# One score pair moved between the halves of a unit's transposes, and row-sum transposes moved behind the score pairs

**Trace summary.** How to read it: one execution, slowest core, us unless ns; L and a number is a source line. 1 busy time by engine, 2 the same in 40 slices (tenths; PEclk the granted TensorE clock), 3 DMA queues, 4 the chain that set the end, 5 groups by cost and what they waited for, 6 DMA issues and landing times.

```text
span 228.2 us, 4802 instructions; the slowest of 8 cores (225.2 to 228.2 us)
## 1 busy us (share of the span) xinstructions
PE 219.8 (96%) x1804; PEld 174.1 (76%) x1804; DVE 174.8 (77%) x320; ACT 156.8 (69%) x279; POOL 77.5 (34%) x97
## 2 busy tenths in 40 slices
PE   6999999999999999999999999999999999999991
PEld 5798889988999888786677676767677677666780
DVE  0287992588716768999798898898897997986864
ACT  2454895058830419999979889889889888876600
POOL 8100582178512905036032121220310320570352
PEclk9999999999999999999999999999999999999999
DMA  5898990000044241961110110100101100010012
GB/s 131 216 255 273 279 297 27 0 1 0 3 108 102 70 115 40 212 153 50 46 37 0 37 36 8 52 12 19 54 3 28 44 0 3 0 46 3 3 46 93
DMA packets 14214, 16.56 MB, mean 73 GB/s; under 512 B 2928, under 2 KB 10608, under 8 KB 14192
## 3 DMA queue, kind: packets, MB, share of 16 engines
q1 hardware_dynamic: 14000, 16.00, 25.9%
q10 hardware_dynamic: 192, 0.26, 0.4%
HBM read 8.39 MB, written 1.05 MB: 41 GB/s over the span
## 4 chain that ended last, share of the span: by engine, by line
PE 87%; ACT 5%; DMA 3%; DVE 2%; issue 1%; SPq 0%; POOLq 0%; POOL 0%; DVEq 0%
PE PS L855 25%; PE PS L642 23%; PE PS L871 12%; PE PS L820 12%; PE PS L759 3%; PE PS L678 3%; PE PS L695 2%; ACT nr L1091 2%; DMA pt<-in_L_gnn_Wk 2%; PE PS L891 2%; PE PS L655 2%; ACT pt L1123 1%; PE PS L905 1%; DMA KS<-k 1%; PE PS L742 1%; PE PS L720 1%
## 5 line engine op out<-in xcount | busy, mean ns | idle before, releaser
L1297 DVE CUSTOM_DVE_ANT_0 nr<-PS,negmask 128x1024 f32<-128x1024 f32 x48 | 57.6, 1220 | 8.1 <-PE PS L820 7.3
L1091 ACT ACTIVATE nr<-nr,least 128x1024 f32<-128x1024 f32 x48 | 55.1, 1148 | 4.9 <-DVE least L1297 4.8
L855 PEld LDWEIGHTS PS<-ident,nr 128*128 128x128 f32 x384 | 41.5, 141 | 14.9 <-issue 11.3
L855 PE MATMUL PS<-ident,nr 128*128 128x128 f32 x384 | 50.7, 279 | 0.9 <-ACT nr L1091 0.5
L1123 ACT ACTIVATE pt<-PS 128x512 f32<-128x512 f32 x64 | 38.1, 596 | 15.5 <-PE PS L855 15.2
L1384 DVE COPY pt<-PS 128x512 f32<-128x512 f32 x56 | 38.5, 691 | 4.9 <-PE PS L855 4.8
L820 PE MATMUL PS<-KS,QS 128*128 128x512 f32 x128 | 39.3, 419 | 0.2
L575 POOL TENSOR_TENSOR rrow<-rowsum,minus 128x8 f32<-128x8 f32 (+1 forms) x8 | 12.5, 1562 | 59.9 <-ACT xs L1091 59.9
L871 PE MATMUL PS<-pt,vs 128*32 128x256 f32 x448 | 30.2, 385 | 0.0
L820 PEld LDWEIGHTS PS<-KS,QS 128*128 128x128 f32 x128 | 21.2, 189 | 3.5 <-DVE least L1297 0.9
L642 PE MATMUL PS<-v0h,rel 128*128 128x256 f32 x128 | 23.8, 284 | 0.0
(11 more groups left out here) (121 smaller groups left out, 308.1 us busy)
## 6 DMA issues: line engine op xcount, KB each, us to landing
negmask<-in_adj SPq DMA_DIRECT2D x4, 1024.0 KB, 14.2
KS<-k SPq DMA_DIRECT2D x16, 128.0 KB
QS<-QO SPq DMA_DIRECT2D x48, 32.0 KB, 1.9
KS<-k SPq DMA_DIRECT2D x20, 64.0 KB, 2.0
xTin<-in_xT SPq DMA_DIRECT2D x4, 256.0 KB, 5.2
xs<-in_x SPq DMA_DIRECT2D x1, 1024.0 KB, 13.1
QS<-qlo SPq DMA_DIRECT2D x24, 32.0 KB, 1.9
out<-x SPq DMA_DIRECT2D x3, 256.0 KB, 2.2
```

The source lines that it names most:

```text
L855: last = nc.tensor.transpose(PS[:, to, i * P:(i + 1) * P], ring[u % NRING][:, t * P:(t + 1) * P], ident[:])
L1091: act.activation(ring[u % NRING], ring[u % NRING], ACT.Exp, bias=least[:, u:u + 1], scale=-1.0, accum_out=rowsum[:, u:u + 1]).then_inc(pro ...
L1297: v.tensor_tensor_reduce(out=ring[u % NRING], in0=PS[:, k:k + 2].rearrange("p k n -> p (k n)"), in1=negmask[:, q0 // P + qi], scale=1.0, s ...
```

**Starting point.**

| what | value |
|---|---|
| time, median of 3 runs | 228.94 us (fastest 228.87) |
| the profiled execution's own time | 230.29 us |
| its span, slowest core (core 5) | 228.2 us |
| spans of all cores | 225.2 to 228.2 us |
| TensorE matmul busy | 219.8 us, 96% |
| VectorE busy | 174.8 us, 77% |
| ScalarE busy | 156.8 us, 69% |
| GpSimd busy | 77.5 us, 34% |
| chain that ended last | TensorE 87%, ScalarE 5%, DMA 3%, VectorE 2% |

**Reference program.**

```python
q = (x @ Wq + bq).reshape(b, n, H, HD)
k = (x @ Wk + bk).reshape(b, n, H, HD)
v = (x @ Wv + bv).reshape(b, n, H, HD)
scores = jnp.einsum('bqhd,bkhd->bhqk', q, k) / jnp.sqrt(jnp.float32(HD))
scores = scores + (1.0 - adj)[None, None, :, :] * -1000000000.0
attn = jax.nn.softmax(scores, axis=-1)
out = jnp.einsum('bhqk,bkhd->bqhd', attn, v).reshape(b, n, d)
return out @ Wo + bo
```

**Change tried.** On TensorE, in odd units up to 49, the first of the two score pairs now stands between the unit's two halves of transposes; with the two halves of the even unit ahead, that is between the third and fourth half of the pair. The second score pair stays behind the fourth half. On VectorE the mask and minimum of the first score pair moves ahead of the copy of the second half. The row-sum transposes move behind the scores of their unit, and ScalarE copies them out behind the next exponential, no longer ahead of it. No instruction is added or left out.

```diff
@@ -126,6 +126,11 @@
+def between_halves(u):
+
+    return u < RING_END and u % 2 == 1
@@ -843,18 +848,16 @@
                 else:
                     pe.wait_ge(pt_b, 1 + n + 1 - copied_by_act(n + 1))
 
-            def turn(u):
-
-                if u <= RING_END:
-                    pe.wait_ge(probs, u + 1)
-                for k, (kind, turned) in enumerate((("a", turned_a), ("b", turned_b))):
-                    to = piece_bank((kind, u))
-                    wait_copied(piece_in_front((kind, u), to))
-                    for i in range(TH):
-                        t = k * TH + i
-                        last = nc.tensor.transpose(PS[:, to, i * P:(i + 1) * P],
-                                                   ring[u % NRING][:, t * P:(t + 1) * P], ident[:])
-                    last.then_inc(turned, 1)
+            def turn_half(u, k):
+
+                kind, turned = (("a", turned_a), ("b", turned_b))[k]
+                to = piece_bank((kind, u))
+                wait_copied(piece_in_front((kind, u), to))
+                for i in range(TH):
+                    t = k * TH + i
+                    last = nc.tensor.transpose(PS[:, to, i * P:(i + 1) * P],
+                                               ring[u % NRING][:, t * P:(t + 1) * P], ident[:])
+                last.then_inc(turned, 1)
 
             def outputs(g, t):
 
@@ -949,14 +952,21 @@
             pe.wait_ge(raw_a, 1)
             for u in range(UNITS):
                 g, r = divmod(u, UPG)
-                turn(u)
+                behind = scores_behind(u)
+                if u <= RING_END:
+                    pe.wait_ge(probs, u + 1)
+                turn_half(u, 0)
+                if between_halves(u):
+                    score(behind[0])
+                    behind = behind[1:]
+                turn_half(u, 1)
+                if g >= LAST - 1 and r == 2:
+                    project_out(g - LAST + 1)
+
+                for n in behind:
+                    score(n)
                 if u < RING_END and r == SUMS_AT and g >= 1:
                     turn_rowsums(g - 1)
-                if g >= LAST - 1 and r == 2:
-                    project_out(g - LAST + 1)
-
-                for n in scores_behind(u):
-                    score(n)
                 if u in (1, 3, 5):
                     project_last(u // 2)
                 if g >= LAST - 1 and r == (3 if g == LAST else 4):
@@ -1128,10 +1138,10 @@
                     act.activation(pt[:, g % 2, j, TH:T, qi * P:(qi + 1) * P],
                                    PS[:, piece_bank(("b", u))].rearrange("p (t q) -> p t q", q=P), ACT.Copy) \
                         .then_inc(pt_c, 1)
+                if u + 2 < UNITS:
+                    exps(u + 2)
                 if u < RING_END and g >= 1 and r == SUMS_AT:
                     rowsums_out(g - 1)
-                if u + 2 < UNITS:
-                    exps(u + 2)
                 if g >= LAST - 1 and r == (3 if g == LAST else 6):
                     rowsums_out(g - 1)
             for qi in range(QT):
@@ -1379,13 +1389,17 @@
 
                     for head in range(HPG):
                         dve.wait_ge(ks_in[1][head], K_LOADS[1])
+                behind = masks_behind(u)
+                if between_halves(u):
+                    mask_scores(behind[0])
+                    behind = behind[1:]
                 if not act_copies_second(u):
                     dve.wait_ge(turned_b, u + 1)
                     v.tensor_copy(pt[:, g % 2, j, TH:T, qi * P:(qi + 1) * P],
                                   PS[:, piece_bank(("b", u))].rearrange("p (t q) -> p t q", q=P)).then_inc(pt_b, 1)
                 if r == 0 and 2 <= g < LAST:
                     group_out(g - 2)
-                for n in masks_behind(u):
+                for n in behind:
                     mask_scores(n)
                 if g == LAST and r == 5:
                     group_out(LAST - 1)
```

**Effect.** Faster: a run takes 0.82% less time than it did.

The changed kernel takes 227.28 us in the median; the ratio to the kernel before is 0.9918, with a 95% interval of 0.9900 to 0.9936. It is faster by 0.8%, about 1.9 us, where 0.44 us were forecast. The ratio compares fast executions alone: some others, six of 20 before and one of 20 after, took over 245 us, the one after with four cores at a granted clock of 0.82 to 0.87. The median span of a core went from about 226.6 to 224.4 us.

A forecast was written before the change was run, and what follows sets the result against it. TensorE was taken to bound the stage from 104 to 186 us. Row sums saving 0.75 us less 0.5 us for cuts gave about 0.25 us, perhaps a little more from the ramp: 228.94 to about 228.5 us, range 227.0 to 230.3.

The forecast's parts named there:

- The bound: From 104 to 186 us TensorE sets the pace, busy for all 82.00 us; VectorE has 74.06 and ScalarE 73.04 us of work.
- VectorE's earlier minimum: Starting the minimum about 0.5 us earlier helps only VectorE, which does not set the pace.
- the later copy of a second half: An odd unit's second copy waits behind a 1.22 us minimum; its bank is wanted about 2 us on, so no new wait.
- reason against more than 2%: A gain over 2% would need more idle TensorE time than the stage from 104 to 186 us has; chance 0.02.
- the price of the cut: Scores cut once more into the transposes of 25 pairs cost TensorE an estimated 0.02 us each, 0.5 us in all.
- The row sums: Two row-sum transposes take 0.22 us behind scores against 0.37 behind transposes: 0.15 us saved in five groups, 0.75 us.
- The strongest way to a slower kernel: Eight transposes behind scores cost 0.19 us more; 25 pairs cost 4.75 us less 0.75, ending near 232.9; slower by over 2%: 0.03.
- The ramp: Before 104 us, where TensorE idles for 0.86 us, a little more gain may come.

**Why the prediction had the direction and missed the size.**

**The main cause.** The kernel got faster because TensorE no longer waits for PSUM banks in its long stage. Three banks take the transposed pieces in turn, so the fourth half of a pair of units needs the bank of the first. Before, the weight loads of twelve transposes were through 1.29 us after the pair began, but ScalarE's copy of the first half ended only then or a little later, and the fourth half was late by 0.03 to 0.09 us in each pair; once in a group the row-sum transposes waited for VectorE's copy of the second half and took 0.15 us longer. On core 5 this adds up to 1.00 us over the 20 pairs of the stage and 0.77 us over its five groups; the cuts give a little of it back, at most 0.01 us each. A score pair of 0.47 us between the first half and the fourth covers both. Sixteen transposes went from 1.93 to 1.99 us down to 1.90, the row-sum transposes from 0.37 to 0.22, and the stage from 81.47 to 79.80 us. Two runs show it from opposite sides: with the copies of every second unit a quarter shorter from unit 16 on, and nothing moved, the old kernel's stage fell to 80.17 us, and the same shorter copies in the changed kernel left it at 79.79.

**The bound.** The prediction said that TensorE sets the pace of the stage, that VectorE's earlier minimum is worth nothing, and that the later copy of a second half causes no new wait. All three held: with VectorE's old order put back the stage took 79.79 us. Its reason against more than 2%, that the stage has no idle time of TensorE, held in size only: some 1.7 us of waits were hidden in the full matmul row.

**The step that failed: the price of the cut.** The prediction put 0.02 us of cost on each of 25 cuts, 0.5 us in all. The cost is at most 0.01 us a cut, by the four scores that took 0.93 us together and 0.94 in two pairs. What it lacked was the wait that the cut covers. It took the 1.94 us of sixteen transposes as work, because the matmul row was full, and it asked only whether the moved copy would cause a new wait, not whether an old one stood there. Its own rate of 0.11 us a transpose gives 0.44 us for the fourth half; the chain had 0.48 (1.94 less the 1.46 that the first three take in the changed kernel) or more. The trace of before held this too, in the chain of core 5 near the end, where eight transposes stand behind products as they do at the start of each pair:

```profile
186.04 1.02 PE PS L855 x8
```

With the 0.87 us that eight more took a little later, sixteen should take 1.89 us, and took 1.94. The term of 0.5 us of cost was a gain instead: made alone, the cut took the stage from 81.47 to 79.79 us, 1.68 us; the row sums moved alone give 0.76 us of that, and the cut behind them the other 0.91.

**The row sums: right size, wrong reason.** The forecast saving was 0.75 us for moving the row-sum transposes behind the scores, put down to what stands ahead of them. Moved alone they saved 0.76 us. But with the cut alone, and the row sums still directly behind transposes, they took 0.22 us too and the stage was 79.79 us. They had waited for a copy, and either half of the change covers that wait; the two savings do not add up. So the forecast of a small gain had its direction by luck: it came from a term that was right in size for a wrong reason, less a cost of the cut, which in fact gained.

**The strongest way to a slower kernel did not hold.** It feared that the switch from scores to transposes costs 0.19 us in each of 25 pairs, 4.75 us in all. It rested on eight transposes that took 1.06 us behind a score pair near the end of the kernel, against 0.87 elsewhere, and said itself that this might be a wait for a copy. It was: with the pair put one half earlier, eight transposes directly behind it took 0.87 us. The weight loads of before at the feared place, core 5:

```profile
196.13 0.42 PEld L855 LDWEIGHTS PS<-ident,xs 128*128 128x128 f32 x4 [0.22 <-ACT pt L1123]
...
196.75 0.42 PEld L855 LDWEIGHTS PS<-ident,xs 128*128 128x128 f32 x4 [0.20 <-DVE pt L1384]
```

Both halves there waited for a bank: the loads stood idle for 0.22 us up to ScalarE's copy and for 0.20 us up to VectorE's. From unit 50 on the kernel gives all first halves one bank and all second halves another, so a piece there follows the same half of the unit before, and not the third piece before it as in the long stage. This answer stood in the trace of before and would have shown the kind of wait that the change removes.

**The ramp.** A little was forecast from the stretch between the first scores and the first products, and 0.27 us came, from 21.90 to 21.63 us. It belongs to the cut on TensorE: with the row sums alone moved the ramp took 21.89 us, with the row sums in their old place and the cut 21.62, with the cut but VectorE's old order 21.62 as well. With the pair one half earlier it took 21.46. Which wait of the ramp went was not isolated.

The Trainium skill, in "Perfetto Trace Analysis", section Optimization Strategy, says that the same gap repeating on the engine that should be saturated can mean too little SBUF or PSUM for the next tile; this case agrees, with a pause of 0.03 to 0.09 us in each pair, waiting for the copy that frees one of three banks. No run gave the pieces a fourth bank.

**What to carry to other kernels.**

Where an engine looks full and goes in a fixed cycle, compare the length of a run of equal instructions with their own rate, and look at the weight loads for pauses: here 1.94 us against 1.89 for sixteen transposes was the whole clue. When pieces rotate through few banks, try other work between a piece and the next user of its bank: here 0.47 us of it covered waits of 0.03 to 0.15 us, and two places in between did equally well, with stages of 79.80 and 79.79 us. Two changes that cover the same wait must not be summed: ask of each what the other leaves of its gain.

**What was not expected of the hardware.**

Cutting the transposes of 128 x 128 with a score pair of 128 x 512 cost TensorE next to nothing: four transposes behind the pair took 0.44 us, at the 0.11 us each of transposes in a row, and a pair of scores 0.47 us against 0.93 for four. The changed long stage then repeats on all eight cores within 0.02 us, where it spread over 0.14 us before.
